# Adding a norm's result to a projection: eight narrow products a tile against a recomputed tile and one wide product a half

## The chip, the cores and the metric

The kernel runs on all 8 cores of one Trainium2 chip. Each core takes 2048 of the 16384 tokens, with copies of all weights, and no core waits for another. The metric is device time in microseconds of the slowest core; the kernel before takes 988.03 us (median of 3 runs, 987.35 to 990.42). A core has TensorE (matrix products into PSUM), VectorE, ScalarE and GpSimd (arithmetic), and SyncE, which here only issues DMAs; the engines run side by side and wait for each other through semaphores.

## The reference

```python
x = L0_attn_x                                     # [2, 8192, 1024]
x = x + layernorm(attn(layernorm(x)))             # the stage of this change
x = x + layernorm(ffn(layernorm(x)))              # routed to 1 of 4 experts

def attn(x):                                      # x is the first norm's result
    xs, z = split(x @ W_in.T)                     # 2048 channels each
    xc = silu(causal_conv4(xs) + conv_b)
    a = softplus((xc @ W_x.T)[..., :32] @ W_dt.T + b_dt)
    out = (xc * a * silu(z)) @ W_out.T
    return out + x                                # "shortcut": the norm's result is added
```

The change is about the last line: `out + x`, where x is the first norm's result and not the input.

## The kernel before, in words

Every engine has its own program, written out in order by a Python function (`sp`, `pool`, `pe`, `dve`, `act`). There is no scheduler: an engine runs its instructions in that order and waits at `wait_ge` until a semaphore has reached a number.

1. First norm (0 to 99 us). A tile is 128 tokens (`x0` to `x4`, five buffers in turn). ScalarE scales it into `lnb` (`norm_x`, L1286), TensorE transposes it, and ScalarE or VectorE copies it into `lnT`, 8 blocks of 128 model columns by 2052 tokens, the first 4 columns for the three tokens before the core's own (the halo).
2. Input projection, convolution and gate (to 277 us). For each of 2 x 16 groups of channels (`gs`) TensorE multiplies `lnT` with `W_in` (L665), ScalarE copies out and applies Silu, VectorE does the four taps of the convolution. Some iterations have batches of softplus (`BATCH`).
3. Output projection (277 to about 430 us), the loop over `it` in `pe`, `dve` and `act`, one tile of 128 tokens an iteration. TensorE does the two halves (512 of the 1024 columns) of tile `it`: 16 products with `wout` (L745), and then 4 narrow products (L749), each with a block of `lnT` as its stationary and the identity as its moving operand, which transposes the norm's result back and adds it in PSUM. Ahead of each half stand two products for softplus, the "dt pair" (`pe_dt`, L735). VectorE takes mean and variance from PSUM, adds the scaled result to the input tile `x` in place (L955, semaphore `t_ve`), and takes the next norm's statistics; ScalarE makes the second norm (`ln2`, L1367), TensorE transposes it (L767), ScalarE copies it out (`ln2T`, L1357), and the router's products follow. ScalarE also does the softplus of the tokens to come, an Exp pair (L1466) and a Ln pair (L1473) twice an iteration, up to `it` = 10; the dt pair of the second half waits until the Ln pair of the first half's is through (`sp_act`).
4. Router's tables, gather, experts, second projection, last norms (430 us to the end).

The input tile that VectorE adds to has to be loaded a second time (`sp_reload`, L390). Tiles 0 to 4 are reloaded early, as soon as the first norm has left the buffers. Tile t + 4, from tile 5 on, is reloaded into the buffer of tile t - 1: SyncE stores x2 of tile t (L366, `x_tok`), waits for `ln2_act` of tile t, stores ln2 (L368, `ln_tok`), and only then issues the reload of tile t + 4, which also waits for the store of x2 of tile t - 1. ScalarE writes ln2 of tile t in iteration t + 2; VectorE wants the reloaded tile t + 4 in iteration t + 5.

Of the kernel before, what the change touches and what calls it, by code (L numbers as in the profile page):

```python
# [8 lines left out]
BF16 = mybir.dt.bfloat16  # L9
I32 = mybir.dt.int32  # L10
AF = mybir.ActivationFunctionType
# [6 lines left out]
TT = TOK + HALO  # L18
D = 1024
NT = 16  # L20
LW = 2052
X2W = 1025
NWIN = 11
WIN = 256
# [14 lines left out]
def pack_weights(inp):  # L39
# [50 lines left out]
    "sp_pe", "ex_act", "sp_act", "ya_ve",  # L90
    "op_pe", "bn1_ve", "rs2_pl", "t_ve", "bn2_ve", "rs3_pl", "ln2_act", "tp_pe", "lt_act",
    "z7_ve", "lg_pe", "oh_ve", "rk_pe", "pos_ve", "inv_pe", "inv_ve", "ix_pe", "or_pe", "or_act", "ord_out", "ord_in",
# [21 lines left out]
def build():  # L114
# [57 lines left out]
    for i in range(5):  # L172
        sb(f"x2g{i}", [128, X2W], F32, R1 + 4128 * i)
    sb("lnT", [128, 8 * LW], BF16, R2)
    for i in range(3):
        sb(f"xc{i}", [128, 1024], BF16, R2 + 32832 + 2048 * i)
        sb(f"ln2{i}", [128, 1024], BF16, R2 + 32832 + 2048 * i)
    for i in range(2):
        sb(f"xs{i}", [128, 1028], BF16, R2 + 38976 + 2080 * i)
    for i, off in enumerate((R2 + 38976, R2 + 40000, R2 + 43136, R3 + 131072)):  # L180
        sb(f"a{i}", [128, 512], BF16, off)
        sb(f"ab{i}", [128, 512], BF16, R3 + 123040 + 1024 * i)
    sb("ln2T", [128, 1024], BF16, R2 + 41024)
    sb("xsT", [128, NCH * 1024], BF16, R2)
    sb("tab", [128, 512], F32, R2 + 38976)
# [21 lines left out]
    sb("row", [128, TOK + WIN], I32, R3 + 81920)  # L207

    lnT = T["lnT"][:].rearrange("p (k w) -> p k w", w=LW)
    yv = T["y"][:].rearrange("p (c w) -> p c w", w=TOK)  # L210
    wout = T["wout"][:].rearrange("p (k d) -> p k d", d=1024)
    wc = T["wc"]
# [113 lines left out]
    with contextlib.ExitStack() as es:  # L326
# [333 lines left out]
        def mix_group(t, gs, j, slot, c0, n):  # L660
            q = use(gs, j)
            if q >= 4:
                t.wait_ge(S["mix_act"], q - 3)
            for k in range(8):
                ins = t.matmul(PS[q % 4][:, 0:n], win[slot][:, 128 * k:128 * (k + 1)], lnT[:, k, c0:c0 + n],  # L665
                               start=(k == 0), stop=(k == 7))
            ins.then_inc(S["mix_pe"], 1)

        def pe_start(t):
            for i in range(6):  # L670
                pe_ln_transpose(t, i)
# [5 lines left out]
            mix_group(t, 0, 0, 0, 1, 3)  # L677
            mix_group(t, 0, 1, 0, 4, 512)
            pe_ln_transpose(t, 6)
            t.wait_ge(WINS[1], 16)  # L680
            mix_group(t, 0, 3, 1, 4, 512)
            pe_ln_transpose(t, 7)
            t.wait_ge(WINS[2], 16)
            mix_group(t, 1, 0, 2, 1, 3)
            mix_group(t, 1, 1, 2, 4, 512)
            pe_ln_transpose(t, 8)
            t.wait_ge(WINS[3], 16)
            mix_group(t, 1, 3, 3, 4, 512)
            t.wait_ge(S["tev_act"], 5)
            t.wait_ge(S["tev_ve"], 4)  # L690
            for gs in range(2):
                mix_group(t, gs, 2, 2 * gs, 516, 512)
                mix_group(t, gs, 4, 2 * gs + 1, 516, 512)

        def pe_xs(t, gs):
            r = 2 * gs
            t.wait_ge(WINS[r % 6], 16 * (r // 6 + 1))
            if gs < 16:
                mix_group(t, gs, 0, r % 6, 1, 3)
                mix_group(t, gs, 1, r % 6, 4, 512)  # L700
                mix_group(t, gs, 2, r % 6, 516, 512)
            else:
                if gs == 16:
                    t.wait_ge(S["tev_act"], 9)
                    t.wait_ge(S["tev_ve"], 8)
                mix_group(t, gs, 0, r % 6, 1028, 512)
                mix_group(t, gs, 1, r % 6, 1540, 512)

        def pe_z(t, gs):
            r = 2 * gs + 1  # L710
            t.wait_ge(WINS[r % 6], 16 * (r // 6 + 1))
            j0, c0 = (3, 4) if gs < 16 else (2, 1028)
            mix_group(t, gs, j0, r % 6, c0, 512)
            mix_group(t, gs, j0 + 1, r % 6, c0 + 512, 512)

# [23 lines left out]
        def pe_outproj(t, it, half):  # L739
            bank = 2 * (it % 2) + half  # L740
            if 1 <= it <= 10 and (it, half) != (1, 0):
                for u in range(2):
                    pe_dt(t, 20 + 4 * it + 2 * half + u)
            for k in range(16):
                t.matmul(PS[bank][:], yv[:, k, 128 * it:128 * (it + 1)], wout[:, k, 512 * half:512 * (half + 1)],  # L745
                         start=(k == 0), stop=False, skip_group_check=True)
            for j in range(4):
                k = 4 * half + j
                ins = t.matmul(PS[bank][:, 128 * j:128 * (j + 1)], lnT[:, k, 4 + 128 * it:4 + 128 * (it + 1)],  # L749
                               T["id_bf"][:], start=False, stop=(j == 3), skip_group_check=True)  # L750
# [102 lines left out]
        def dve(v):  # L853
# [28 lines left out]

            def evac_ln(i):
                v.wait_ge(S["tr_pe"], i + 1)
                v.tensor_copy(lnT[:, :, 4 + 128 * (i - 1):4 + 128 * i],
                              PB[7].rearrange("p (k j) -> p k j", j=128)).then_inc(S["tev_ve"], 1)

            v.memset(T["negh"][:], -0.5)
# [382 lines left out]
        def act(s):  # L1271
# [17 lines left out]
            def evac_ln(i):  # L1289
                s.wait_ge(S["tr_pe"], i + 1)  # L1290
                if i == 0:
                    s.copy(lnT[:, :, 1:4], PB[6][:, 0:32].rearrange("p (k j) -> p k j", j=4)[:, :, 0:3]
                           ).then_inc(S["tev_act"], 1)
                else:
                    s.copy(lnT[:, :, 4 + 128 * (i - 1):4 + 128 * i],
                           PB[6].rearrange("p (k j) -> p k j", j=128)).then_inc(S["tev_act"], 1)

            s.preload_act_table_set("silu_and_others")
# [21 lines left out]
            for gs in range(33):  # L1320
                if gs == 1:
                    act_xs_half(s, 1, 1)
                if 2 <= gs < 32:
                    act_xs(s, gs)
                if gs < 8:
                    norm_x(9 + gs)
                if gs >= 1:
                    p = gs - 1
                    if p >= 3:
                        s.wait_ge(S["xp_pe"], p - 2)  # L1330
                        s.wait_ge(S["pz_ve"], p - 2)
                    s.wait_ge(S["cv_ve"], conv_done(p))
                    s.activation(xc[p % 3][:], acc[p % 2][:], AF.Silu,
                                 bias=T["conv_b"][:, p % 16:p % 16 + 1]).then_inc(S["xc_act"], 1)
                if gs == 1:
                    act_z(s, 1, 1)
                if 2 <= gs < 32:
                    s.wait_ge(S["pz_ve"], gs - 1)
                    act_z(s, gs, 0)
                    act_z(s, gs, 1)  # L1340
                if 9 <= 8 + gs <= 16 and (8 + gs) % 2 == 0:
                    evac_ln(8 + gs)
                if gs in BATCH:
                    if gs == 18:
                        s.wait_ge(S["cst2"], 48)
                    s.preload_act_table_set("natural_log_exp_and_others")
                    for u in (0, 2):
                        act_softplus(s, 4 * BATCH[gs] + u)
                    s.preload_act_table_set("silu_and_others")
            s.preload_act_table_set("natural_log_exp_and_others")  # L1350
            for it in range(NT + 3):
                i = it - 3
                if 0 <= i < NT:
                    s.wait_ge(S["tp_pe"], i + 1)
                    if i >= 1:
                        s.wait_ge(S["lg_pe"], i)
                    s.copy(T["ln2T"][:], tp_bank(i)).then_inc(S["lt_act"], 1)  # L1357
                if 1 <= it <= 10:
                    act_softplus(s, 20 + 4 * it)
                i = it - 2  # L1360
# [91 lines left out]
        def act_xs(s, gs):  # L1452
# [5 lines left out]
            act_xs_half(s, gs, 0)  # L1458
            act_xs_half(s, gs, 1)

        def act_softplus(s, u):

            for n in (u, u + 1):
                s.wait_ge(S["sp_pe"], n + 1)
                ps = dt_buf(n)[0]
                s.activation(ps[:], ps[:], AF.Exp, bias=T["b_dt"][:, n % 16:n % 16 + 1]  # L1466
                             ).then_inc(S["ex_act"], 1)
            for n in (u, u + 1):
                if n >= 4:
# [47 lines left out]
```

## Time and profile before

| | |
|---|---|
| median of 3 runs | 988.03 us (987.35 to 990.42) |
| profiled execution | 989.34 us |
| its span, slowest core (3) | 987.5 us |
| spans of the cores | 981.2 to 987.5 us |
| busy, TensorE | 925.7 us (94%) |
| busy, VectorE | 631.3 us (64%) |
| busy, ScalarE | 502.3 us (51%) |
| busy, GpSimd | 229.6 us (23%) |
| the chain that ended last | TensorE 70%, VectorE 11%, DMA 7%, ScalarE 3% |
| L745 (output projection) | 512 products, 117.6 us, 383 ns each |
| reloads and loads of x (SyncE) | 32, 512 KB each, 6.4 us to landing (median) |

How to read it: the span runs from the first to the last instruction of a core; the execution's own time is a little longer. Busy times are sums over the span, and engines work side by side, so they don't add up to it. A product's duration in the profile is longer than its distance to the next, because products are pipelined; the distance of two starts is what it costs. The chain follows the work that ended last backwards from instruction to releaser.

### The profile page before, as it was taken

What the parts mean: (1) busy time and instruction counts of PE and PEld (TensorE: products, weight loads), DVE (VectorE), ACT (ScalarE), POOL (GpSimd) and SP (SyncE); (2) the same over time, 40 slices, a digit from 0 to 9 for tenths busy, and PEclk for the clock granted to TensorE, in tenths of its full rate; (3) what the DMA queues carried; (4) which work ended last, traced back from release to release, by engine and by line L of the source; (5) the groups of instructions that cost most, each with busy time, mean ns of one, the idle gap of its engine ahead of it and who ended that gap; (6) DMA issues with size and microseconds to landing.
All of it is one profiled execution on the core that took longest, in us unless ns stands there. A gap on an engine that the chain in (4) does not pass through costs nothing.

```text
span 987.5 us, 18622 instructions; the slowest of 8 cores (981.2 to 987.5 us)
## 1 busy us (share of the span) xinstructions
PE 925.7 (94%) x6447; PEld 547.1 (55%) x6447; DVE 631.3 (64%) x1641; ACT 502.3 (51%) x942; POOL 229.6 (23%) x385
## 2 busy tenths in 40 slices
PE   3999999999999999958999999999999999999992
PEld 3444444444434555527888888888885444444440
DVE  5798777787866888772366666666660320357964
ACT  4575445888746774223456555555552000168643
POOL 4332211111022222234111111111114102226530
PEclk8999999999999999968999999999999999999996
DMA  9966557656359656375266777777778959987751
GB/s 218 212 145 138 86 71 116 107 94 107 54 74 188 156 160 155 124 117 161 58 107 112 127 126 116 122 113 125 121 117 147 279 76 141 164 209 234 238 180 59
DMA packets 54100, 134.69 MB, mean 136 GB/s; under 512 B 7988, under 2 KB 16308, under 8 KB 54007
## 3 DMA queue, kind: packets, MB, share of 16 engines
q0 software_dynamic: 41568, 102.37, 57.0%
q1 hardware_dynamic: 12440, 31.14, 11.2%
q8 instruction: 53, 0.87, 0.4%
q14 instruction: 39, 0.32, 0.1%
HBM read 180.50 MB, written 20.99 MB: 204 GB/s over the span
## 4 chain that ended last, share of the span: by engine, by line
PE 70%; DVE 11%; DMA 7%; issue 5%; ACT 3%; POOL 2%; DVEq 0%; POOLq 0%; ACTq 0%
PE ps L847 23%; PE ps L665 22%; PE ps L615 10%; PE ps L745 7%; PE ps L832 4%; DMA x2g<-x_tok,idxc 3%; DMA y_out<-Y,idxc 2%; DVE st L872 1%; DMA x<-x_loc 1%; DVE st L873 1%; PE ps L817 1%; DMA win<-w_in_t 1%; PE ps L735 1%; DVE Y L1059 1%; PE ps L720 1%
## 5 line engine op out<-in xcount | busy, mean ns | idle before, releaser
L665 PE MATMUL ps<-lnT,win 128*128 128x512 bf16 (+1 forms) x1152 | 232.8, 357 | 4.7 <-ACT xs L1445 2.5
L1492 ACT ACTIVATE h<-ps,b1w 128x256 f32 (+1 forms) x352 | 157.3, 447 | 143.2 <-PE ps L847 93.1
L665 PEld LDWEIGHTS ps<-lnT,win 128*128 128x128 bf16 x1152 | 100.7, 98 | 125.9 <-issue 13.6
L847 PE MATMUL ps<-xsT,wc 128*128 128x256 bf16 (+1 forms) x1344 | 127.4, 255 | 0.0
L1107 DVE SCALAR_TENSOR_TENSOR acc<-xs,conv_w,acc 128x512 f32<-128x512 bf16 x180 | 121.8, 746 | 0.0
L847 PEld LDWEIGHTS ps<-xsT,wc 128*128 128x128 bf16 x1344 | 115.0, 98 | 10.8
L745 PE MATMUL ps<-wout,y 128*128 128x512 bf16 x512 | 117.6, 383 | 0.0
L1228 DVE COPY wc<-wq 128x512 bf16 x336 | 93.2, 298 | 36.3 <-PE ps L832 6.4
L1398 ACT ACTIVATE junk<-Y,fsc 128x1024 bf16<-128x1024 f32 x32 | 36.5, 1142 | 147.4 <-DVE fsc L1076 133.1
L615 PE MATMUL ps<-wq,h 128*128 128x512 bf16 x512 | 110.7, 379 | 0.0
L847 PE MATMUL ps<-xsT,wd 128*128 128x256 bf16 x672 | 98.0, 272 | 2.0 <-DVE wc L1228 0.3
L615 PEld LDWEIGHTS ps<-wq,h 128*128 128x128 bf16 x512 | 50.1, 98 | 60.2
L522 POOL DMA_DIRECT2D wq<-w_t x56 | 30.1, 539 | 221.1 <-DVE wc L1228 200.6
L745 PEld LDWEIGHTS ps<-wout,y 128*128 128x128 bf16 x512 | 48.1, 98 | 59.1 <-issue 7.2
L1228 DVE COPY wd<-wq 128x512 bf16 x168 | 49.6, 296 | 31.8 <-PE ps L847 18.5
L417 POOL DMA_DIRECT2D win<-w_in_t x64 | 35.0, 548 | 147.7 <-PE ps L665 147.7
L847 PEld LDWEIGHTS ps<-xsT,wd 128*128 128x128 bf16 x672 | 58.4, 97 | 18.2 <-DVE wd L1228 6.9
L1267 DVE SCALAR_TENSOR_TENSOR Y<-ps,Y 128x512 f32<-128x512 f32 x32 | 21.5, 690 | 69.3 <-PE ps L615 68.7
L847 PE MATMUL ps<-xsT,we 128*128 128x256 bf16 (+1 forms) x448 | 55.2, 245 | 1.8 <-ACT h L1492 0.3
L629 PE MATMUL ps<-h 128*128 128x512 bf16 x256 | 55.4, 379 | 0.0
L640 PE MATMUL ps<-h 128*128 128x512 bf16 x256 | 55.4, 379 | 0.0
L1445 ACT CAST xs<-ps 128x512 bf16<-128x512 f32 x64 | 37.1, 591 | 31.4 <-PE ps L665 31.4
(191 smaller groups left out, 1169.6 us busy)
## 6 DMA issues: line engine op xcount, KB each, us to landing
wq<-w_t POOLq DMA_DIRECT2D x56, 512.0 KB, 5.4
x<-x_loc SPq DMA_DIRECT2D x32, 512.0 KB, 6.4
win<-w_in_t POOLq DMA_DIRECT2D x64, 256.0 KB, 5.0
x_tok<-x SPq DMA_DIRECT2D x16, 512.5 KB, 9.7
wq<-wo_t POOLq DMA_DIRECT2D x16, 512.0 KB, 8.2
h<-wo_t POOLq DMA_DIRECT2D x7, 1024.0 KB, 19.8
wout<-w_out_t POOLq DMA_DIRECT2D x8, 512.0 KB, 7.2
ln_tok<-ln SPq DMA_DIRECT2D x16, 256.0 KB, 3.8
```

The lines of the kernel that those rows point to most:

```text
L615: ins = t.matmul(out_bank(j)[:], h[:, a:a + 128], wq[i][:, 512 * k:512 * (k + 1)], start=(m == 0), stop=(m == 31), skip_group_check=True)
L629: ins = t.matmul(out_bank(b)[:], h[:, c:c + 128], h[:, wc:wc + 512], start=(m == 0), stop=(m == 31), skip_group_check=True)
L640: ins = t.matmul(out_bank(b)[:], h[:, c:c + 128], h[:, wc:wc + 512], start=(m == 0), stop=(m == 31))
L665: ins = t.matmul(PS[q % 4][:, 0:n], win[slot][:, 128 * k:128 * (k + 1)], lnT[:, k, c0:c0 + n], start=(k == 0), stop=(k == 7))
L745: t.matmul(PS[bank][:], yv[:, k, 128 * it:128 * (it + 1)], wout[:, k, 512 * half:512 * (half + 1)], start=(k == 0), stop=False, skip_group ...
L832: ins = t.matmul(ps_first(s, m), wa[2 * m + k // 4][:, bass.ds(v + 128 * (k % 4), 128)], xs_slot(s)[:, k, :], start=(k == 0), stop=(k == 7 ...
L847: ins = t.matmul(ps_slot(s), wc_place(g, s)[:, 128 * k:128 * (k + 1)], xs_slot(s)[:, 4 * kh + k, :], start=(kh == 0 and k == 0 and s < 7), ...
L1107: v.scalar_tensor_tensor(o, src, wcol, o, ALU.mult, ALU.add).then_inc(S["cv_ve" if tap == 3 else "cv_tap"], 1)
L1228: v.tensor_copy(wc_place(g, s), wq[r][:, bass.ds(e, 512)]).then_inc(S["wc_ve"], 1)
L1398: after(s.activation(T["junk"][:], src[:], AF.Square, bias=fsc[:, k:k + 1], accum_out=fsc[:, k + 1:k + 2]))
L1445: s.copy(xs[gs % 2][:, 4 + 512 * j:4 + 512 * (j + 1)], PS[q % 4][:]).then_inc(S["mix_act"], 1)
L1492: s.activation(h[:, bass.ds(v + hrow(m), width(w))], ps, AF.Gelu, bias=T["b1w"][:, 32 * w + m:32 * w + m + 1]).then_inc(S["g_act"], 1)
```

## The change

The norm's result is no longer kept for the output projection. ScalarE computes it once more for each tile, from the reloaded input tile and the mean and variance kept from the first norm, into one of four new buffers `lr0` to `lr3` (bfloat16, laid over the first 1024 columns of the first four blocks of `lnT`). TensorE then adds it with one product of 512 columns a half: the identity is stationary and `lr` moves. The first two tiles are computed in iterations `gs` = 19 and 21 of the stage before, tile `it` + 1 in iteration `it` of the output projection, behind the copy of `ln2T` and ahead of the softplus. The new instruction waits for the tile's reload (`X`) and, from tile 4 on, for the product that last read its buffer (`op_pe`); the wide product waits for `lr_act`. `lnT` loses its four columns for the halo, which gets a small tile of its own; all column numbers shift by 4.

```diff
-LW = 2052
+LW = 2048
...
+    sb("halo", [128, 32], BF16, R2 + 32768)
...
+    for i in range(4):
+        sb(f"lr{i}", [128, 1024], BF16, R2 + 2 * LW * i)
...
-                ins = t.matmul(PS[q % 4][:, 0:n], win[slot][:, 128 * k:128 * (k + 1)], lnT[:, k, c0:c0 + n],
+                ins = t.matmul(PS[q % 4][:, 0:n], win[slot][:, 128 * k:128 * (k + 1)],
+                               lnT[:, k, c0:c0 + n] if n == 512 else halo[:, k, 1:4],
                                start=(k == 0), stop=(k == 7))
...
-            for j in range(4):
-                k = 4 * half + j
-                ins = t.matmul(PS[bank][:, 128 * j:128 * (j + 1)], lnT[:, k, 4 + 128 * it:4 + 128 * (it + 1)],
-                               T["id_bf"][:], start=False, stop=(j == 3), skip_group_check=True)
+            t.wait_ge(S["lr_act"], it + 1)
+            ins = t.matmul(PS[bank][:], T["id_bf"][:], T[f"lr{it % 4}"][:, 512 * half:512 * (half + 1)],
+                           start=False, stop=True, skip_group_check=True)
...
+                if gs in (19, 21):
+                    act_lr(s, (gs - 19) // 2)
...
                     s.copy(T["ln2T"][:], tp_bank(i)).then_inc(S["lt_act"], 1)
+                if 1 <= it < NT - 1:
+                    act_lr(s, it + 1)
                 if 1 <= it <= 10:
                     act_softplus(s, 20 + 4 * it)
...
+        def act_lr(s, t):
+
+            n = 17 + t
+            s.wait_ge(X[n % 5], 16 * (n // 5 + 1))
+            if t >= 4:
+                s.wait_ge(S["op_pe"], t - 3)
+            s.activation(T[f"lr{t % 4}"][:], xt[n % 5][:, 0:D], AF.Identity, scale=rs[:, t + 1:t + 2],
+                         bias=nm[:, t + 1:t + 2]).then_inc(S["lr_act"], 1)
```

The program of ScalarE before, in the output projection from iteration 4 on; the line in front is that of the program before, `a` is the softplus result, `ln` the second norm:

```order
L1357 COPY ln2T<-ps 128x1024 [waits lg_pe,tp_pe]
L1466 ACTIVATE ps<-ps,b_dt 128x512 [waits sp_pe] x2
L1473 ACTIVATE a_124<-ps 128x512 [waits ex_act,ya_ve]
L1473 ACTIVATE a_126<-ps 128x512 [waits ex_act,ya_ve]
L1367 ACTIVATE ln_121<-x_152,nm,rs 128x1024 [waits rs3_pl]
L1466 ACTIVATE ps<-ps,b_dt 128x512 [waits sp_pe] x2
L1473 ACTIVATE a_128<-ps 128x512 [waits ex_act,ya_ve]
L1473 ACTIVATE a_130<-ps 128x512 [waits ex_act,ya_ve]
```

The same iteration of the changed program, where L1475 is the new instruction, L1483 the Exp and L1490 the Ln; its wait for `x2` is the wait for the reload of tile 5:

```order
L1363 COPY ln2T<-ps 128x1024 [waits lg_pe,tp_pe]
L1475 ACTIVATE lr_134<-x_155,nm,rs 128x1024 [waits op_pe,x2]
L1483 ACTIVATE ps<-ps,b_dt 128x512 [waits sp_pe] x2
L1490 ACTIVATE a_125<-ps 128x512 [waits ex_act,ya_ve]
L1490 ACTIVATE a_127<-ps 128x512 [waits ex_act,ya_ve]
L1375 ACTIVATE ln_122<-x_157,nm,rs 128x1024 [waits rs3_pl]
L1483 ACTIVATE ps<-ps,b_dt 128x512 [waits sp_pe] x2
L1490 ACTIVATE a_129<-ps 128x512 [waits ex_act,ya_ve]
L1490 ACTIVATE a_131<-ps 128x512 [waits ex_act,ya_ve]
```

One row is new, and both softplus pairs and the second norm now stand behind its waits. SyncE's program is the same in both kernels.

TensorE before, the two halves of a tile in the same stage:

```order
L735 MATMUL ps<-dt,wdt 128x512 [waits sp_act]
L745 MATMUL ps<-wout,y 128x512 x16
L749 MATMUL ps<-id_bf,lnT 128x128 x4
L786 MATMUL ps<-oh,up_bf 128x4 [waits oh_ve]
L790 MATMUL ps<-ohs,one_bf 128x4
L778 MATMUL ps<-wrt,ln2T 128x4 [waits lt_act]
L778 MATMUL ps<-wrt,ln2T 128x4 x7
L735 MATMUL ps<-dt,wdt 128x512 [waits sp_act] x2
L745 MATMUL ps<-wout,y 128x512 x16
L749 MATMUL ps<-id_bf,lnT 128x128 x4
```

And the same place of the changed program (L750 is the product with `wout`, L753 the new wide one, L740 the dt pair):

```order
L740 MATMUL ps<-dt,wdt 128x512 [waits sp_act]
L750 MATMUL ps<-wout,y 128x512 x16
L753 MATMUL ps<-lr_133,id_bf 128x512 [waits lr_act]
L790 MATMUL ps<-oh,up_bf 128x4 [waits oh_ve]
L794 MATMUL ps<-ohs,one_bf 128x4
L782 MATMUL ps<-wrt,ln2T 128x4 [waits lt_act]
L782 MATMUL ps<-wrt,ln2T 128x4 x7
L740 MATMUL ps<-dt,wdt 128x512 [waits sp_act] x2
L750 MATMUL ps<-wout,y 128x512 x16
L753 MATMUL ps<-lr_133,id_bf 128x512 [waits lr_act]
```

Four rows of 128 columns have become one of 512 with a wait of its own; nothing else moved.

## Rows read from the trace of the kernel before

**Rows 1.** The page: busy time of TensorE and its weight loads.
```profile
PE 925.7 (94%) x6447; PEld 547.1 (55%) x6447; DVE 631.3 (64%) x1641; ACT 502.3 (51%) x942; POOL 229.6 (23%) x385
```

**Rows 2.** Spans and granted TensorE clock of the cores.
```profile
core 1: 985.7 us, clock 0.977
core 3: 987.5 us, clock 0.975
```

**Rows 3.** The chain that ended last, core 3: start us, us, what.
```profile
320.09 3.56 PE ps L745 x16
323.65 0.22 PE ps L749 x4
...
406.23 0.75 DVE x L955
...
414.47 0.75 DVE x L955
```

**Rows 4.** ScalarE in order of time, core 1: start, us, line, operands, count.
```profile
308.25 1.27 ACT L1367 ACTIVATE ln<-x,nm,rs 128x1024 bf16<-128x1024 f32 x1
...
314.98 1.25 ACT L1466 ACTIVATE ps<-ps,b_dt 128x512 f32<-128x512 f32 x2
316.13 1.09 ACT L1473 ACTIVATE a<-ps 128x512 bf16<-128x512 f32 x2
317.09 1.27 ACT L1367 ACTIVATE ln<-x,nm,rs 128x1024 bf16<-128x1024 f32 x1
...
369.72 1.09 ACT L1473 ACTIVATE a<-ps 128x512 bf16<-128x512 f32 x2
```

**Rows 5.** Core 1, reload of tile 5, its landing; landing of the store behind.
```profile
309.91 0.46 SPq L390 DMA_DIRECT2D x<-x_loc  x1
DMA to landing us min/median/max: 11.3/11.3/11.3
...
DMA to landing us min/median/max: 15.6/15.6/15.6
```

**Rows 6.** TensorE, core 3, in order of time, and the narrow products' weight loads.
```profile
320.02 3.63 PE L745 MATMUL ps<-wout,y 128*128 128x512 bf16 x16
323.48 0.39 PE L749 MATMUL ps<-id_bf,lnT 128*128 128x128 bf16 x4
323.71 0.61 PE L767 MATMUL ps<-id_bf,ln 128*128 128x128 bf16 x8
...
L749 PEld LDWEIGHTS ps<-id_bf,lnT x128: 97/98/98, 280.9 to 417.8; 128*128 128x128 bf16 x128
```

**Rows 7.** The first norm on ScalarE, core 3: ns least, median, most.
```profile
L1286 ACT ACTIVATE lnb<-x,nm,rs x17: 1230/1240/1242, 5.4 to 87.8; 128x1024 bf16<-128x1024 f32 x16, 3x1024 bf16<-3x1024 f32 x1
```

**Rows 8.** ScalarE, core 3, in order of time; idle time before in brackets.
```profile
187.81 1.15 ACT L1333 ACTIVATE xc<-acc,conv_b 128x1024 bf16<-128x1024 f32 x1 [0.72 <-DVE acc L1107]
...
289.82 1.24 ACT L1466 ACTIVATE ps<-ps,b_dt 128x512 f32<-128x512 f32 x2 [8.26 <-PE ps L735]
...
298.30 1.24 ACT L1466 ACTIVATE ps<-ps,b_dt 128x512 f32<-128x512 f32 x2 [4.01 <-PE ps L735]
```

**Rows 9.** TensorE, core 1, in order of time, and a stretch with granted clock.
```profile
290.20 0.87 PE L735 MATMUL ps<-dt,wdt 32*128 32x512 bf16 x2 [1.84 <-ACT a L1473]
291.01 5.31 PE L745 MATMUL ps<-wout,y 128*128 128x512 bf16 x16
...
371.94 0.39 PE L735 MATMUL ps<-dt,wdt 32*128 32x512 bf16 x2
...
291.00:296.20 5.20, 5.20 (x18) 2.02 (x18) 2.91 (x6) 1.87 (x4) 1.05 (x3) 0.67 1.03 158
```

**Rows 10.** Landings of reloads on core 1: the first five, the last six.
```profile
DMA to landing us min/median/max: 6.6/7.5/11.3
DMA to landing us min/median/max: 9.2/10.2/10.7
```

**Rows 11.** Landings of the last six reloads on core 3.
```profile
DMA to landing us min/median/max: 4.6/4.7/6.6
```

More of the change, by code:

```diff
@@ L89 @@
     "mix_pe", "mix_act", "cv_tap", "cv_ve", "xc_act", "xp_pe", "pz_ve", "dt_ve",
-    "sp_pe", "ex_act", "sp_act", "ya_ve",
+    "lr_act", "sp_pe", "ex_act", "sp_act", "ya_ve",
     "op_pe", "bn1_ve", "rs2_pl", "t_ve", "bn2_ve", "rs3_pl", "ln2_act", "tp_pe", "lt_act",
@@ L209, in build @@
     lnT = T["lnT"][:].rearrange("p (k w) -> p k w", w=LW)
+    halo = T["halo"][:].rearrange("p (k w) -> p k w", w=4)
     yv = T["y"][:].rearrange("p (c w) -> p c w", w=TOK)
@@ L676, in pe_start @@
             t.wait_ge(S["tev_ve"], 2)
-            mix_group(t, 0, 0, 0, 1, 3)
-            mix_group(t, 0, 1, 0, 4, 512)
+            mix_group(t, 0, 0, 0, -1, 3)
+            mix_group(t, 0, 1, 0, 0, 512)
             pe_ln_transpose(t, 6)
             t.wait_ge(WINS[1], 16)
-            mix_group(t, 0, 3, 1, 4, 512)
+            mix_group(t, 0, 3, 1, 0, 512)
             pe_ln_transpose(t, 7)
             t.wait_ge(WINS[2], 16)
-            mix_group(t, 1, 0, 2, 1, 3)
-            mix_group(t, 1, 1, 2, 4, 512)
+            mix_group(t, 1, 0, 2, -1, 3)
+            mix_group(t, 1, 1, 2, 0, 512)
             pe_ln_transpose(t, 8)
             t.wait_ge(WINS[3], 16)
-            mix_group(t, 1, 3, 3, 4, 512)
+            mix_group(t, 1, 3, 3, 0, 512)
             t.wait_ge(S["tev_act"], 5)
@@ L691, in pe_start @@
             for gs in range(2):
-                mix_group(t, gs, 2, 2 * gs, 516, 512)
-                mix_group(t, gs, 4, 2 * gs + 1, 516, 512)
+                mix_group(t, gs, 2, 2 * gs, 512, 512)
+                mix_group(t, gs, 4, 2 * gs + 1, 512, 512)
         def pe_xs(t, gs):
@@ L698, in pe_xs @@
             if gs < 16:
-                mix_group(t, gs, 0, r % 6, 1, 3)
-                mix_group(t, gs, 1, r % 6, 4, 512)
-                mix_group(t, gs, 2, r % 6, 516, 512)
+                mix_group(t, gs, 0, r % 6, -1, 3)
+                mix_group(t, gs, 1, r % 6, 0, 512)
+                mix_group(t, gs, 2, r % 6, 512, 512)
             else:
@@ L705, in pe_xs @@
                     t.wait_ge(S["tev_ve"], 8)
-                mix_group(t, gs, 0, r % 6, 1028, 512)
-                mix_group(t, gs, 1, r % 6, 1540, 512)
+                mix_group(t, gs, 0, r % 6, 1024, 512)
+                mix_group(t, gs, 1, r % 6, 1536, 512)
         def pe_z(t, gs):
@@ L711, in pe_z @@
             t.wait_ge(WINS[r % 6], 16 * (r // 6 + 1))
-            j0, c0 = (3, 4) if gs < 16 else (2, 1028)
+            j0, c0 = (3, 0) if gs < 16 else (2, 1024)
             mix_group(t, gs, j0, r % 6, c0, 512)
@@ L884, in evac_ln @@
                 v.wait_ge(S["tr_pe"], i + 1)
-                v.tensor_copy(lnT[:, :, 4 + 128 * (i - 1):4 + 128 * i],
+                v.tensor_copy(lnT[:, :, 128 * (i - 1):128 * i],
                               PB[7].rearrange("p (k j) -> p k j", j=128)).then_inc(S["tev_ve"], 1)
@@ L1291, in evac_ln @@
                 if i == 0:
-                    s.copy(lnT[:, :, 1:4], PB[6][:, 0:32].rearrange("p (k j) -> p k j", j=4)[:, :, 0:3]
+                    s.copy(halo[:, :, 1:4], PB[6][:, 0:32].rearrange("p (k j) -> p k j", j=4)[:, :, 0:3]
                            ).then_inc(S["tev_act"], 1)
                 else:
-                    s.copy(lnT[:, :, 4 + 128 * (i - 1):4 + 128 * i],
+                    s.copy(lnT[:, :, 128 * (i - 1):128 * i],
                            PB[6].rearrange("p (k j) -> p k j", j=128)).then_inc(S["tev_act"], 1)
```

## The prediction

> **What bounds the kernel now.** I read the page first: TensorE is busy 94% of the span [rows 1], so only work that lies on TensorE, or makes it wait, can move the time. Next the spans of the cores: the slowest is core 3 with 987.5 us, but core 1 has 985.7 [rows 2], so it is the slowest as soon as it loses 2 us more than core 3. Then the chain that ended last, in the stage that the change touches, the output projection (277 to 430 us). Up to tile 8 it runs on TensorE without a gap: 16 products in 3.56 us, the four narrow ones in 0.22, then transposes or the dt pair and the next half [rows 3]; a tile takes 8.93 us ((369.72 - 316.13) / 6, from one Ln to the sixth after it [rows 4]). From 364 us on it is VectorE, with 8.24 us a tile (406.23 to 414.47, [rows 3]). Last I read ScalarE and the DMA queue of SyncE in one tile, on core 1 [rows 4, 5], because the new instruction goes there and waits for a transfer.
>
> **TensorE: four narrow products become one wide.** A half has 128 columns x 4 before and 512 x 1 after, the same number. The four narrow ones start at 323.48 and the next instruction at 323.71, so they take 0.23 us, 57 ns each; their weight loads of 98 ns are hidden, since they would need 0.39 [rows 6]. Sixteen wide ones start at 320.02 and the narrow ones behind them at 323.48: 0.216 us each [rows 6]. The exchange gains 0.225 - 0.216 = 0.009 us a half, 0.3 us over 32 halves. From both sides: nothing if the new wait costs an issue gap, and 0.39 - 0.216 = 0.17 us a half, 5.6 us in all, if the loads were not hidden. I take 0.3, as the starts show it.
>
> The Trainium skill (TensorE: Matmul & The Clock Gate, Back-to-back issue gap) gives for a stream of load and matmul pairs about 81 ns at 128 columns and 131 ns at 512. By it the exchange would gain 4 x 81 - 131 = 193 ns a half, an estimate of 6.2 us. The starts in this trace, 57 and 216 ns [rows 6], don't agree with it; they agree with the formula of the same section for the isolated gap, columns / 2.4 + 2.5 ns.
>
> **ScalarE: sixteen new instructions.** Each has the shape of the first norm, 128x1024 float32 to bfloat16, 1.24 us alone [rows 7] and 1.15 from its start to the next one's, since instructions in a row overlap by 0.1 (Exp takes 1.25 us and Ln starts 1.15 behind it [rows 4]). The first two lie in the projection stage behind a Silu, where ScalarE waits for VectorE 0.72 us a few instructions on [rows 8], with like gaps on both sides of it; the third stands ahead of the first softplus of the stage, where ScalarE sat idle 8.26 us, and the fourth ahead of a wait of 4.01 [rows 8]. These four cost nothing. From the iteration of tile 3 on one stands behind the copy of ln2T and ahead of the softplus. By itself that delays the softplus by 1.15 us. TensorE's second dt pair needs the first pair's Ln: Ln ends at 369.72 + 1.09 = 370.81 and the dt pair starts at 371.94 [rows 4, 9], so 1.13 us of slack cover it.
>
> **The wait is the cost.** In the iteration of tile 4 the new instruction reads x of tile 5, and this is no longer a tile that lay there. SyncE issues the reload of tile t + 4 behind the store of ln2 of tile t; ScalarE writes ln2(t) in iteration t + 2, and now wants x(t + 4) in iteration t + 3. Before, only VectorE wanted it, in iteration t + 5, and no row shows it waiting. So a loop closes that goes once round a tile: ln2 ends, SyncE stores it and issues the reload, it lands, the new instruction runs, Exp and Ln, ln2. Behind the waiting instruction on ScalarE stand the softplus, for whose Ln TensorE's dt pair waits, and with it the whole second half. On core 1:
> - new instruction to Exp 1.15 us; Exp at 314.98 to the end of ln2 at 317.09 + 1.27 = 318.36: 3.38 us [rows 4];
> - end of ln2 at 308.25 + 1.27 = 309.52 to the reload's issue at 309.91: 0.39 us [rows 4, 5];
> - landing: over the first five reloads 6.6 to 11.3 us, over the other six 9.2 to 10.7 on core 1; 4.6 to 6.6 over the last six on core 3 [rows 10, 11].
> The loop takes 4.92 us and the landing. In the rows the landings overlap the store of x2 of the tile before, which takes 15.6 us to land [rows 5]; with a longer tile the queue empties between two tiles. So I take the lowest landing of core 1, 6.6. The loop is then 11.52 us, against 8.93 before [rows 4]: 2.59 us more a tile.
>
> The Trainium skill (DMA: Bandwidth & Descriptors, Anatomy of one DMA) fits a transfer as 2.0 us and bytes / 436 GB/s. For 512 KB that is an estimate of 3.2 us, and the loop would be 8.1 us, shorter than a tile. No reload in these rows landed that soon; the trace disagrees, by 1.4 us at least [rows 10, 11].
>
> **The sum, on core 1, the slowest after.**
> - First time: the reload of tile 5 is issued 1.15 us later, at 311.06, and took 11.3 us [rows 5]; it lands between 321.2 (if the queue's older transfers set its landing) and 322.4. I take 321.8. Exp then starts at 322.95 and not 314.98: 8.0 us late.
> - Six more times round, to the iteration of tile 10, the last with softplus: 6 x 2.59 = 15.5. Together 23.5.
> - Less the slack at the dt pair, 1.1: TensorE's second half of tile 10 is 22.4 late.
> - The clock: at 290 us TensorE waited 1.84 us, and the 16 products after it took 5.31 us and not 3.63, at a granted clock of 0.67 over that stretch, a mean between its levels of 1.2 and 2.4 GHz [rows 9]. Each stall of 2.6 us or more may bring this back; inside the loop it costs nothing (TensorE's own tile is 8.93 us, with 1.7 more 10.6, under 11.5), only the last one shows. Between 0 and 1.7 I take 0.8.
> - Less 0.3 on TensorE. Sum 22.9.
> From tile 11 on there is no softplus, and the loop is 1.15 + 1.24 + 0.39 + 6.6 = 9.4 us against VectorE's 8.24; but the new result is wanted one tile later than it is written, and four rounds lose 4.6 us of some 9. Nothing is given back either: VectorE runs at its own 8.24 us a tile to the end, and the later stages wait for the router's tables.
> Core 1 goes to 985.7 + 22.9 = 1008.6 us. Core 3, with its median landing of 4.7 us [rows 11], gets a loop of 9.62 and some 8 us, so 996. The span grows from 987.5 to 1008.6, by 21.1. The profiled execution of 989.34 us would be 1010.4; it was 1.3 above the median of the runs, 988.03, so the median would be 1009.
>
> The layout (rows of 2048, the halo in a tile of its own, the columns 4 to the left) changes no count of instructions; I take it at nothing. y already has the new row length of 4096 bytes and is read in this stage at full pace, 0.216 us a product [rows 6].
>
> **Rivals.**
> 1. The reload is in time but for the first. A landing of 4.0 us in an empty queue makes the loop 8.9 us, no longer than the tile; core 3's lowest is 4.6 [rows 11]. The first costs 8.0 - 1.1 on core 1: 992.6, and 994 for the time. Against it: on core 1 nothing is under 6.6.
> 2. No change: the loop and the first reload are hidden too. That needs the reload of tile 5 by 314.98, in 3.9 us (the DMA page's 3.2 would do it). Time 988. Against it: 11.3 us in that place.
> 3. Faster: the weight loads of the narrow products did cost TensorE, 0.17 us a half, and the reload is no bound: 988.0 - 5.6 = 982.4; by the rule of the TensorE page 981.8. Against it: the starts.
> 4. Much slower: the landings stay at the 9.2 to 10.7 us that core 1 shows in its last six, because the two transfers behind each other still fill the queue. At 9.7 the loop is 14.6, and the sum 8.0 + 6 x 5.7 - 1.1 + 0.8 = 42: 1028 for the time. Against it: that rate comes of a tile every 8.9 us, and a longer loop relieves it.
>
> **Chances.** Forecast 0.75, rival 1 0.08, rival 2 0.05, rival 3 0.03, rival 4 0.09. The range: with core 3's lowest landing, 4.6 us, the sum is 8.0 + 6 x 0.59 - 1.1 - 0.3 = 10.1, a core 1 of 995.8 and a time of 996; with 9.2, the lowest of core 1's last six, it is 8.0 + 6 x 5.19 - 1.1 + 0.5 = 38.5, a time of 1025. I take these. Within 0.3% (3 us, about what a measurement of this kernel can tell from no change) 0.05, faster 0.03, slower 0.92.
>
> **What would show it.** The new ScalarE line should show idle time that ends with the DMA of x, some 2 to 7 us a tile from tile 5 on and none on tiles 0 to 4; the Exp starts of that stretch should lie 10.5 to 12.5 us apart on core 1 and nearer 9.7 on core 3; TensorE should wait for ScalarE's Ln at every second dt pair, not at the wide product; the wide product should take 0.216 us from start to start; core 1 should have lost more than core 3; VectorE's tail of five tiles should keep 8.24 us. I am wrong if the new line's wait is short, if the reloads land under 5 us on cores 1 and 5, or if TensorE's stalls stand elsewhere.

## The result and the profile after

The changed kernel takes 1002.25 us (median of 4 runs, 1001.3 to 1004.27) against 988.44 us of the kernel before (4 runs, 987.35 to 990.42): a ratio of 1.0139, 95% interval 1.012 to 1.0159. It is slower, by 13.8 us; 1009 was forecast. The profiled execution took 1004.27 us, 2.0 over that median.

The page of the changed kernel, span and busy time by engine:

```profile
span 1002.5 us, 18458 instructions; the slowest of 8 cores (987.0 to 1002.5 us)
PE 933.1 (93%) x6351; PEld 545.4 (54%) x6351; DVE 631.1 (63%) x1641; ACT 519.6 (52%) x958; POOL 226.7 (23%) x385
```

Against [rows 1] TensorE has 96 instructions fewer (128 narrow products gone, 32 wide ones come), yet it is busy for 7.4 us more (the page is of core 3 before and of core 2 after; on core 3 itself it is 6.1 more); ScalarE has 16 more. Time was added to TensorE although it was given less to do. The spans of the cores:

```profile
core 1: 997.6 us, clock 0.977
core 2: 1002.5 us, clock 0.972
core 3: 997.2 us, clock 0.974
...
core 5: 987.0 us, clock 0.979
```

Against [rows 2] core 1 lost 11.9 us and core 3 9.7. The slowest is core 2, which had 982.7 and lost 19.8; core 5 lost 2.0. The same program costs 2 to 20 us from core to core, so a mean over cores and the slowest core are two questions here.

I cut each span in three: the start to the first product of the output projection; the stage, from there to the start of the last copy of ln2T; and the rest. Over the eight cores the stage grew from a mean of 150.6 us (149.5 or 151.2 on each) to 164.7 (158.4 to 169.9), by 14.1; the rest fell from 557.3 to 554.9, by 2.3; the stage began 0.9 earlier. That is the mean span, 984.15 to 995.0, up 10.9. So everything that was lost was lost in the projection.

The new line on core 2, its sixteen durations and what ended ScalarE's idle time before it:

```profile
L1475 ACT ACTIVATE lr<-x,nm,rs x16: 1239/1241/1257, 182.8 to 419.2; 128x1024 bf16<-128x1024 f32 x16
  DMA x<-x_loc: 17.8, 9
```

It costs 1.24 us each, as [rows 7] let expect, and waits 17.8 us in nine places for the reload of x. ScalarE on the same core, in order of time (start, us, line, operands; idle time before in brackets):

```profile
313.27 1.01 ACT L1363 COPY ln2T<-ps 128x1024 bf16<-128x1024 bf16 x1 [1.44 <-PE ps L771]
320.19 1.24 ACT L1475 ACTIVATE lr<-x,nm,rs 128x1024 bf16<-128x1024 f32 x1 [5.91 <-DMA x<-x_loc]
321.34 1.22 ACT L1483 ACTIVATE ps<-ps,b_dt 128x512 f32<-128x512 f32 x2
...
330.55 1.01 ACT L1363 COPY ln2T<-ps 128x1024 bf16<-128x1024 bf16 x1 [3.74 <-PE ps L771]
331.45 1.24 ACT L1475 ACTIVATE lr<-x,nm,rs 128x1024 bf16<-128x1024 f32 x1
343.43 1.24 ACT L1475 ACTIVATE lr<-x,nm,rs 128x1024 bf16<-128x1024 f32 x1 [2.90 <-DMA x<-x_loc]
354.78 1.24 ACT L1475 ACTIVATE lr<-x,nm,rs 128x1024 bf16<-128x1024 f32 x1 [2.27 <-DMA x<-x_loc]
365.44 1.24 ACT L1475 ACTIVATE lr<-x,nm,rs 128x1024 bf16<-128x1024 f32 x1
375.30 1.24 ACT L1475 ACTIVATE lr<-x,nm,rs 128x1024 bf16<-128x1024 f32 x1 [0.78 <-DMA x<-x_loc]
385.09 1.24 ACT L1475 ACTIVATE lr<-x,nm,rs 128x1024 bf16<-128x1024 f32 x1 [0.72 <-DMA x<-x_loc]
```

From start to start the rounds take 11.3, 12.0, 11.3, 10.7, 9.9 and 9.8 us, against 8.93 before [rows 4]. The reader should see two kinds. In the second, the third and the last two the transfer ends the idle time, and the round is the loop that the prediction named: 4.92 us and a landing, of 7.1 us in the second and of 4.9 in the last two. In the first the new line does not wait for the transfer at all: it waits behind the copy of ln2T, and that waits 3.74 us for TensorE's transposes; the fourth is of the same kind. TensorE on that core shows why, and its waits in the stage (275 to 436 us: total, times, longest):

```profile
323.12 1.09 PE L740 MATMUL ps<-dt,wdt 32*128 32x512 bf16 x2 [5.57 <-ACT a L1490]
324.15 5.70 PE L750 MATMUL ps<-wout,y 128*128 128x512 bf16 x16
...
330.76 3.63 PE L750 MATMUL ps<-wout,y 128*128 128x512 bf16 x16
...
338.66 0.38 PE L753 MATMUL ps<-lr,id_bf 128*128 128x512 bf16 x1
338.88 0.61 PE L771 MATMUL ps<-id_bf,ln 128*128 128x128 bf16 x8
...
PE ps L740 <- ACT a L1490: 12.5, 6, 5.6
...
324.10:329.70 5.60, 5.60 (x18) 2.09 (x18) 4.77 (x19) 2.71 (x5) 1.11 (x3) 0.62 0.48 148
```

TensorE waits for the softplus at the second dt pair, 12.5 us in six places, 1.84 of them as before [rows 9]; nowhere does it wait at the wide product. After the wait of 5.57 us the 16 products take 5.70 and not 3.63, at a granted clock of 0.62, a mean between its levels of 1.2 and 2.4 GHz (the last row is that stretch; columns as in [rows 9]). They come again after the wait of 1.87 at 357 us (5.31 us), but not after that of 2.50 at 346, where the next 16 took 3.63. The wide product takes 0.22 us from start to start.

The landings of the reloads on core 1, of five in a row:

```profile
L394 SPq DMA_DIRECT2D x<-x_loc x5: 429/429/431, 357.9 to 396.0; - x5
...
DMA to landing us min/median/max: 4.8/5.0/5.4
```

The two issued behind these, at 404 and 411 us, took 4.5 and 4.0. Before, the last six took 9.2 to 10.7 there [rows 10].

### The profile page after: what moved, and what is told of

The parts are those of the page before. It is cut to its first block, busy times and chain, and to the rows that moved or that the text cites. A ratio compares the mean times of both kernels' runs of the same rounds, so it can differ in the third digit from the quotient of the medians.

```text
span 1002.5 us, 18458 instructions; the slowest of 8 cores (987.0 to 1002.5 us)
## 1 busy us (share of the span) xinstructions
PE 933.1 (93%) x6351; PEld 545.4 (54%) x6351; DVE 631.1 (63%) x1641; ACT 519.6 (52%) x958; POOL 226.7 (23%) x385
## 3 DMA queue, kind: packets, MB, share of 16 engines
q1 hardware_dynamic: 12440, 31.14, 11.3%
## 4 chain that ended last, share of the span: by engine, by line
PE 66%; DVE 10%; DMA 9%; issue 6%; ACT 5%; POOL 2%; another core or an unknown queue 0%; DVEq 0%; SPq 0%; POOLq 0%; ACTq 0%
PE ps L851 23%; PE ps L669 22%; PE ps L619 10%; DMA x<-x_loc 4%; PE ps L836 4%; PE ps L750 3%; DMA x2g<-x_tok,idxc 2%; DMA y_out<-Y,idxc 2%; DVE st L876 1%; ACT lr L1475 1%; DVE st L877 1%; DVE Y L1063 1%; PE ps L725 1%; DVE Y L1062 1%; DVE Y L1073 1%
## 5 line engine op out<-in xcount | busy, mean ns | idle before, releaser
L669 PE MATMUL ps<-lnT,win 128*128 128x512 bf16 x1024 | 229.3, 381 | 4.0 <-ACT xs L1453 2.5
L669 PEld LDWEIGHTS ps<-lnT,win 128*128 128x128 bf16 x1024 | 97.3, 98 | 122.3 <-issue 10.7
L750 PE MATMUL ps<-wout,y 128*128 128x512 bf16 x512 | 121.4, 392 | 0.0
L750 PEld LDWEIGHTS ps<-wout,y 128*128 128x128 bf16 x512 | 49.1, 100 | 62.4 <-issue 12.5
```

## The experiments

Ten kernels ran. The stage is compared core by core in the profiled executions; times are ratios to the kernel before on the same chip.

**Take the new instruction out of the loop, leave the rest of the change.** `e1_lr_last` moves it from ahead of the first softplus of an iteration to behind the second.

```
                     s.copy(T["ln2T"][:], tp_bank(i)).then_inc(S["lt_act"], 1)
-                if 1 <= it < NT - 1:
-                    act_lr(s, it + 1)
                 if 1 <= it <= 10:
...
                     act_softplus(s, 22 + 4 * it)
+                if 1 <= it < NT - 1:
+                    act_lr(s, it + 1)
```

> The changed kernel, with the new ScalarE instruction of tile it + 1 moved from ahead of the first softplus to the end of ScalarE's iteration, behind the second softplus. Same work, same reload, same wait; only what is queued behind the wait differs. Theory of the loop (ln2, store, reload, new instruction, softplus, ln2 closes a ring longer than a tile): the ring no longer runs through the softplus and ln2, the reload has some 4 us more to land, and the time goes back to 987 to 990 us, with no wait of TensorE for Ln but the one of 1.8 us at the stage's start. Rival, the extra work (1.15 us a tile on ScalarE, more SBUF traffic) costs by itself: it stays at 998 to 1003. Rival, the landings are what is slow whatever waits for them: TensorE then waits at the wide product, 995 us or more.

Measured: 0.9984 (0.9968 to 1.0001), not to be told from the kernel before, and some 1.5% less than the changed kernel. The stage is 151.0 us on seven cores and 149.3 on one: the two levels of before. TensorE waits for Ln once, 1.84 us. The new line still waits for transfers, up to 15.7 us on a core, and it costs nothing, since nothing stands behind it that anybody wants soon. The same kernel run again as `e10_lr_last`:

> The kernel with the new ScalarE instruction at the end of the iteration, measured again beside the one with filling alone. Its stage was 0.2 us shorter than that of the kernel before at the same clock, so by the trace its time should be 0.9998; the 0.9984 of the first measurement would then have been the chance of which cores fell in clock. If the recomputed norm does earn something outside the stage, it is 0.9984 again.

Measured: 0.9992 (0.998 to 1.0004), stage 149.3 to 149.4 or 151.0 to 151.1. The whole loss hangs on the place of one instruction.

**The same place, without the transfer.** `e2_no_reload_wait` keeps the instruction ahead of the softplus, but lets it read data that lies there; what is added is then not the norm's result.

```
-            s.wait_ge(X[n % 5], 16 * (n // 5 + 1))
...
-            s.activation(T[f"lr{t % 4}"][:], xt[n % 5][:, 0:D], AF.Identity, ...
+            s.activation(T[f"lr{t % 4}"][:], T["lnT"][:].bitcast(F32)[:, 4096:5120], AF.Identity, ...
```

> The changed kernel, where the new ScalarE instruction stands in its place but reads 1024 float32 elements of the transposed norm's buffer that nothing writes any more, so it has no reload to wait for; the norm's result is thereby replaced by other numbers. Theory of the loop: 987 to 990 us, the instruction's 1.24 us hidden by TensorE, at most 0.2 us a tile at the second dt pair. Rival, ScalarE's extra work ahead of the softplus costs by itself 1.15 us a tile less little slack: 996 us or more.

Measured: 0.9997 (0.9981 to 1.0012), TensorE's waits for Ln as before. So without the wait for the transfer the 1.15 us cost nothing that the time shows. The stage is 151.0 or 152.8 us, though, 1.5 over the levels of before: products first to last 138.6 or 140.3 (before 138.2 or 139.8), and from the last product to the last copy 12.4 where it was 11.3. The 1.15 us does reach the stage's end, by about 1.1 behind the last product and 0.4 through TensorE (0.6 against `e1_lr_last`, which has the wide product too).

**The wait without the instruction.** `e3_wait_alone` adds to the kernel before only the wait, at the same place.

```
+                if 1 <= it < NT - 1:
+                    n = 18 + it
+                    s.wait_ge(X[n % 5], 16 * (n // 5 + 1))
                 if 1 <= it <= 10:
```

> The kernel before, with nothing added but the wait: ScalarE waits for the reload of tile it + 1 at the place where the new instruction would stand, and does no work there. Theory of the loop: without the new instruction's 1.15 us the ring is 3.38 + 0.39 + 4.9 (the landing that the changed kernel shows) = 8.7 us, shorter than the tile's 8.93, so only the first reload costs: 5 to 6 us of wait on tile 5, less 1.1, and 2 us of slower clock behind it: 992 to 996. Rival, the wait costs the same with or without the work: 1000 to 1003.

Measured: 1.0067 (1.0044 to 1.009); the stage is 157.8 us in the mean (152.2 to 163.9), 7.2 over before, half of the change's 14.1. On core 1, ScalarE's idle time and TensorE:

```profile
320.63 1.24 ACT L1469 ACTIVATE ps<-ps,b_dt 128x512 f32<-128x512 f32 x2 [5.70 <-DMA x<-x_loc]
...
341.75 1.24 ACT L1469 ACTIVATE ps<-ps,b_dt 128x512 f32<-128x512 f32 x2 [1.45 <-DMA x<-x_loc]
...
322.45 1.09 PE L735 MATMUL ps<-dt,wdt 32*128 32x512 bf16 x2 [4.23 <-ACT a L1476]
323.47 6.17 PE L745 MATMUL ps<-wout,y 128*128 128x512 bf16 x16
```

One large wait, the clock behind it, and one or two small ones: TensorE waits two or three times on a core, where in the changed kernel it waited four to seven times. Without the instruction's 1.15 us the loop is 3.77 us and a landing, with a landing of 5 no longer than a tile of 8.93. The wait and the 1.15 us each alone cost little or half; together they make a loop that is longer than the tile.

**The wide product alone.** `e4_wide_alone` is the kernel before with one product of 512 columns in place of four of 128.

```
-            for j in range(4):
-                k = 4 * half + j
-                ins = t.matmul(PS[bank][:, 128 * j:128 * (j + 1)], lnT[:, k, 4 + 128 * it:4 + 128 * (it + 1)],
-                               T["id_bf"][:], start=False, stop=(j == 3), skip_group_check=True)
+            ins = t.matmul(PS[bank][:], T["id_bf"][:], lnT[:, it % 4, 4 + 512 * half:516 + 512 * half],
+                           start=False, stop=True, skip_group_check=True)
```

> The kernel before, where the four narrow products a half are replaced by one product of 512 columns with the identity as stationary, which reads 512 columns that lie in the transposed norm's buffer (so what is added is not the norm's result); no new ScalarE work. It prices TensorE's exchange alone. From the starts in the trace (57 ns a narrow product, 216 ns a wide one): 0.3 us less, not to be told from no change in the time, but in the trace the 512 products of the projection should span 0.2 to 0.3 us less at the same clock. Rival, the rule of the Trainium skill (TensorE: Matmul & The Clock Gate, Back-to-back issue gap) of 81 and 131 ns: 6 us less in the time.

Measured: 0.9993 (0.9983 to 1.0004); the stage is 149.3 or 150.9, 0.2 to 0.3 us under the levels of before. So the weight loads of the narrow products were hidden. By the rule of the Trainium skill that the prediction weighed (TensorE: Matmul & The Clock Gate, Back-to-back issue gap) it would have been 6.2 us less, an estimate; the run decides against it here.

**Open the loop on SyncE's side.** `e5_reload_first` issues the reload of tile t + 4 ahead of the wait for ln2 of tile t and its store.

```
+                if 1 <= t <= NT - 5:
+                    sp_reload(s, t + 4)
                 s.wait_ge(S["ln2_act"], t + 1)
                 s.dma_start(out=ln2_tok[128 * t:128 * (t + 1), :], in_=ln2[t % 3][:]).then_inc(SL[t % 3], 16)
-                if 1 <= t <= NT - 5:
-                    sp_reload(s, t + 4)
```

> The changed kernel with one thing moved on SyncE: the reload of tile t + 4 is issued ahead of the wait for ln2 of tile t and its store, not behind them. ScalarE's program is that of the changed kernel. Theory of the loop: the ring is opened on SyncE's side, the reload goes out a good part of a tile earlier, from tile 6 on ScalarE does not wait for it, and the time is 988 to 993 (the first reload may still be late). Rival, the transfers themselves are the bound (the queue is full): the time stays over 998.

Measured: 1.002 (1.0008 to 1.0032); stage 158.1 in the mean (152.7 to 161.3). Core 3, SyncE's issue and the new line:

```profile
307.60 0.33 SPq L394 DMA_DIRECT2D x<-x_loc  x1
...
319.47 1.24 ACT L1475 ACTIVATE lr<-x,nm,rs 128x1024 bf16<-128x1024 f32 x1 [5.88 <-DMA x<-x_loc]
...
330.67 1.24 ACT L1475 ACTIVATE lr<-x,nm,rs 128x1024 bf16<-128x1024 f32 x1
```

Seven cores wait for the transfer once, at tile 5, and one not at all; the later rounds are free of it, so the loop was real. The first wait stays: on core 3 the reload is issued 2.0 us sooner than in the changed kernel (307.60 against 309.59) and the instruction starts 0.17 us sooner (319.47 against 319.64). In the mean over the eight cores it is issued 2.5 us sooner and lands 0.6 later. An earlier issue alone does not make this landing earlier; that the older transfers in the queue hold it is argued and not shown. What remains over before is one stall, the slow products behind it and the tail's 1.1. The stage's 7.5 us over before are those of an execution of 997.39 us, 2.7 over the median of this kernel's, so the typical stage should be shorter.

**The clock.** `e6_fill` gives TensorE 24 products of work that nobody reads at the first stall of the changed kernel.

```
+            if (it, half) == (4, 1):
+                pe_warm(t, PS[bank][:], yv[:, 0, 128 * it:128 * it + 512], 24)
             if 1 <= it <= 10 and (it, half) != (1, 0):
```

> The changed kernel with 24 more products (5.2 us at full pace, written into the bank that the half overwrites) ahead of the second dt pair of tile 4, where TensorE waited 4.5 to 5.6 us on five cores and was slow behind it. It keeps TensorE busy in that wait and changes nothing else. Theory that the clock behind a stall costs as much as the stall: the 16 products behind it take 3.6 us and not 5.5 to 6.2, the slowest core loses 1.5 to 2 us less, some 1000 us. Rival, the slower clock is hidden by the loop, as forecast: no change from 1002 (the first copy of ln2T then comes earlier, but the next reload does not).

Measured: 1.0142 (1.0125 to 1.016), the time of the change. Core 2:

```profile
317.08 5.34 PE L651 MATMUL ps<-y,id_bf 128*128 128x512 bf16 x24
...
343.18 0.87 PE L740 MATMUL ps<-dt,wdt 32*128 32x512 bf16 x2 [2.86 <-ACT a L1492]
343.99 5.31 PE L752 MATMUL ps<-wout,y 128*128 128x512 bf16 x16
```

Behind tile 4 no core has slow products any more, but on four cores they come behind a later stall. The longest stage is 166.7 against 169.9 and the mean 163.3 against 164.7, but the profiled execution here was the fastest of its four and that of the changed kernel the slowest of its; in the time nothing is seen of the 2 us expected. As a test of what the first slow stretch costs this is inconclusive: the stall was filled, and another took its place.

**The queue.** `e7_w1_later` issues three weight loads behind the stage and not in it.

```
-            for n in (2, 3, 8, 9, 10):
+            for n in (2, 3):
                 load_w1(g, n)
...
-            for n in range(4, 8):
+            for n in range(4, 11):
                 load_w1(g, n)
```

> The changed kernel with three of the seven weight loads that GpSimd issues around the stage's start (512 KB each) moved behind the last output projection. They are what keeps the DMA queues full when the reload of tile 5 goes out. Theory that the first reload is late because of them: its landing falls from 10 us to 5 or 6, ScalarE's first wait from 5.9 us to 1 or 2, and with the slower clock that follows it the time falls by 4 to 6 us, to 996 to 998. Rival, the store of x2 ahead of it in the queue is what holds it: little change, 1001 to 1003.

Measured: 1.016 (1.0141 to 1.018). The stage got shorter, 159.6 in the mean, and the new line waits 0.2 to 2.9 us the first time, where it waited 0.87 to 5.91. But the time did not fall to the 996 to 998 expected. The rest of the kernel got longer by 7: on core 5

```profile
PE ps L821 <- DMA xg<-ln_tok,idxw: 12.9, 1, 12.9
```

TensorE waits for the first gather of the experts, which now stands behind the loads that were put off. The traffic was moved from one critical place to another. It shows that other loads helped to make the first landing long.

**Put the instruction last and fill the old stall.** `e8_last_fill` is `e1_lr_last` with 8 products at the 1.84 us wait of tile 1 that both kernels have; `e9_before_fill` is the kernel before with the same 8.

```
+            if (it, half) == (1, 1):
+                pe_warm(t, PS[bank][:], yv[:, 0, 128 * it:128 * it + 512], 8)
             if 1 <= it <= 10 and (it, half) != (1, 0):
```

> The kernel with the new ScalarE instruction at the end of the iteration, and with 8 more products (1.7 us) ahead of the second dt pair of tile 1, where TensorE waits 1.84 us in every kernel and the 16 products behind it take 5.31 us on most cores. Theory of the clock: on every core these take 3.6 us, the stage from its first product to the last copy of ln2T takes 149.3 us on all eight and not 151.0 on seven, and the time is 1.5 to 2 us under that of the kernel without the filling: 0.997 of the kernel before. Rival, the wait is too short a part of it and the fall comes anyway: 0.9985.

> The kernel before with only the 8 filling products of tile 1, and nothing of the change. If the gain of the filled kernel (0.9982 of the kernel before) came from TensorE's clock behind the stall at tile 1, this one has a stage of 149.5 us on all eight cores and a ratio of 0.9980 to 0.9990. If it came from the wide product and the recomputed norm, the ratio is 1.000.

Measured: 0.9982 (0.997 to 0.9994) and 0.9998 (0.9983 to 1.0013). The stage is 149.3 to 149.4 us on all eight cores in the one and 149.5 to 149.6 in the other; core 2 of the first:

```profile
286.64 1.90 PE L651 MATMUL ps<-y,id_bf 128*128 128x512 bf16 x8
288.55 0.87 PE L740 MATMUL ps<-dt,wdt 32*128 32x512 bf16 x2
289.35 3.63 PE L752 MATMUL ps<-wout,y 128*128 128x512 bf16 x16
```

The two levels of before, 149.5 and 151.2, were this one stall's clock: 3.63 here where [rows 9] has 5.31. So the fill gives the stage that was expected of it, but the gain in time expected of `e9_before_fill` is not seen. Of the kernels that compute everything `e8_last_fill` is the fastest, but its 0.2% can't be told from the fill alone, nor the fill from nothing.

## Why the prediction came out as it did

The loop, its place and its cause were right, and the time lies in the range; the forecast was 7 us too high. That it was not further off is luck: for core 1 the sum gave 22.9 us and 11.9 came, and the time grew by 13.8 only because another core, which the forecast did not name, lost more. On core 1, for which the sum was made, the new line starts at

```profile
318.55 1.24 ACT L1475 ACTIVATE lr<-x,nm,rs 128x1024 bf16<-128x1024 f32 x1 [5.10 <-DMA x<-x_loc]
329.61 1.24 ACT L1475 ACTIVATE lr<-x,nm,rs 128x1024 bf16<-128x1024 f32 x1
...
353.02 1.24 ACT L1475 ACTIVATE lr<-x,nm,rs 128x1024 bf16<-128x1024 f32 x1 [3.57 <-DMA x<-x_loc]
...
383.33 1.24 ACT L1475 ACTIVATE lr<-x,nm,rs 128x1024 bf16<-128x1024 f32 x1 [0.64 <-DMA x<-x_loc]
```

| Term, core 1 | forecast | measured |
|---|---|---|
| First round: Exp later than 314.98 | 8.0 | 4.7 (Exp at 318.55 + 1.15 = 319.7) |
| Six rounds over 8.93 | 15.5 | 11.2 (383.33 - 318.55 = 64.8, less 53.6) |
| Slack at the dt pair | -1.1 | -1.1 |
| Clock behind the last stall, TensorE's exchange | +0.5 | nothing that shows |
| Products, first to last | 22.9 | 14.8 (139.9 to 154.7) |
| From the last product to the stage's end | 0 | +1.1 |
| Everything behind the stage | 0 | -3.9 (558.3 to 554.4) |
| Span (the stage began 0.1 earlier) | 22.9 | 11.9 |

- **First round, over-sized.** The reload was to be issued 1.15 us later and to land after 10.1 to 11.3. It was issued 0.66 sooner (309.25 against 309.91 [rows 5]) and landed after 9.3. Sooner, because on this core the 16 products behind the old wait of tile 1, 5.31 us in [rows 9], took 3.63 in this execution, which gave back 1.7:

```profile
290.13 0.87 PE L740 MATMUL ps<-dt,wdt 32*128 32x512 bf16 x2 [1.84 <-ACT a L1490]
290.93 3.63 PE L750 MATMUL ps<-wout,y 128*128 128x512 bf16 x16
```

  On cores 1 to 4 it landed after 9.1 to 10.1 and the new line waited 4.9 to 5.9 us; on the other four after 5.0 to 7.5, with a wait of 0.9 to 3.4.
- **The landing, over-sized: this term of the sum missed most.** 6.6 us was taken as what the queue falls to; those of the last rounds took 4.8 to 5.4, and the rounds that wait for them 9.7 to 9.9. The lowest landing of before was no floor. By the prediction's own list it would be wrong if the reloads landed under 5 us on cores 1 and 5: on core 5 the median was 4.9, on core 1 5.0. That sign was drawn too tight, since with a landing of 4.9 the loop is still 9.8, longer than the tile. Rival 1, a landing near 4 that hides the loop, did not come: the shortest landing in the stage was 3.7 us in the changed kernel, behind the last softplus, and 3.4 in any run, in `e6_fill`. The Trainium skill (DMA: Bandwidth & Descriptors, Anatomy of one DMA) gives its fit for DMAs that GpSimd issues, while SyncE issues these; by it 512 KB are an estimate of 3.2 us, and no reload in the stage landed that soon.
- **The clock, the step that failed.** "Inside the loop it costs nothing" held only for a round of 11.52 us. With landings of 5 the loop is 9.9, and TensorE's tile with a slow half is 10.6 and more: the slow half then sets the round. On core 1 two of the six rounds are of this kind, behind 16 products at 5.50 us after the stall at 321 and at 5.31 after that at 356: they take 11.1 and 10.7, wait for no transfer, and are some 2 us over the loop together, where 0.8 was put in for the clock. With landing and clock mis-sized in opposite directions the sum over the six was off by 4.3 only. The same seen from TensorE: on core 1 its products took 14.8 us more and its waits for Ln 9.9, which leaves 4.9. Of these 1.9 are the clock (3.6 behind the two new stalls, less the 1.7 given back at tile 1); the other 3.0 come beside the waits, as a dt pair behind one takes 0.87 us or more and not 0.39 [rows 9]. On core 2 it leaves 19.1 - 10.7 = 8.4, of which 5.4 are the clock, in three slow stretches: at 324, at 358, and at tile 1, where this core had none before.
- **"VectorE's tail keeps its own 8.24" held, "nothing of ScalarE's 1.15 us shows" did not.** VectorE's tiles stay 8.24 apart, but the stage ends 1.1 us later behind the last product, in the change as in `e2_no_reload_wait`. Only TensorE's slack had been counted as a cover.
- **"Nothing is given back" failed.** TensorE's wait for the experts' first gathers fell from a mean of 5.25 us to 3.0 over the cores, 2.25, nearly the 2.3 by which the rest fell. In `e3_wait_alone`, `e5_reload_first` and `e6_fill`, whose stage is longer too, the mean is 3.1, 4.0 and 2.9; in `e1_lr_last` and `e10_lr_last`, whose stage is that of before, 5.2 and 5.0. A reading of those waits; no run tests it by itself, though the later loads of `e7_w1_later` drove the same wait up to 11 to 13.
- **Which core is slowest, wrong.** It was to be core 1, by its landings before. They did not carry over: core 1's fell to 5, and core 2 lost most, with the longest first wait and three slow stretches. Core 2 had been 4.8 us under the slowest, so 19.8 lost there made the slowest span grow by 15.0. For core 3, where 4.7 was taken for the landing, the forecast was a span of 996, and 997.2 came.
- **TensorE's exchange, right** (0.2 to 0.3 us), and so were the place of the wait (second dt pair), its cause, and that the layout costs nothing (the stage of `e1_lr_last` is that of before).
- **Two slips in its working.** Rival 1's core 1 of 992.6 gives 993 for the time by the forecast's own steps, not 994. And the store that took 15.6 us to land is the one issued behind the reload, as [rows 5] has it, not that of the tile before. Neither moves the forecast.

What stays open: why the first reload lands after 5.0 us on core 5 and after 10.1 on core 2, and why the clock falls behind one wait of 1.9 us and not behind another of 2.5. The runs don't separate either: in `e5_reload_first` it was core 2 that did not wait and core 4 that waited most, so it is no property of a core.

## What to carry to other kernels

Before an instruction that reads a transfer's target is put into an engine's queue, follow what stands behind it back to what issues that transfer: if that closes a ring, its length (here 4.92 us and a landing) against the time of a tile is the cost, and the place behind everything that others want is free, as the same instruction showed in two positions, some 1.5% apart. Take the landing from the queue as it will be loaded, not as it is, and give a range to it. And a stall on TensorE is priced with the products that follow it, even where a longer loop seems to cover them, since a shorter landing uncovers them.

## What the chip showed that was not expected

- In the changed kernel 16 products after a wait of 1.1 to 5.6 us took 5.3 to 6.4 us in place of 3.63, on some cores and after some waits; 8 products put into such a wait of 1.84 us brought 3.63 back on all eight cores.
- On core 1 a reload of 512 KB that landed after 9.2 to 10.7 us with a tile every 8.93 us [rows 10] landed after 4.8 to 5.4 with one every 9.8. Not every core had such long ones before: on core 2 the last six took 4.1 to 6.0 with the tile at 8.93, so the pace of the tiles is not the whole cause. With the tile back at 8.93, in `e1_lr_last`, the landings on core 0 are long again:

```profile
DMA to landing us min/median/max: 5.6/9.0/11.4
```

- Issued 2.0 us sooner, the reload of tile 5 let the instruction on core 3 start 0.17 us sooner; over the eight cores, issued 2.5 us sooner, it landed 0.6 later.
